# The end of attention reordered, one set of last sums, and small constants moved off VectorE

**Profile.** How to read it: one execution, slowest core, us unless ns; L and a number is a source line. 1 busy time by engine, 2 the same in 40 slices (tenths; PEclk the granted TensorE clock), 3 DMA queues, 4 the chain that set the end, 5 groups by cost and what they waited for, 6 DMA issues and landing times. The chain is left out here.

```text
span 245.4 us, 3744 instructions
## 1 busy us (share of the span) xinstructions
PE 232.4 (95%) x1018; PEld 166.7 (68%) x1018; DVE 181.1 (74%) x332; ACT 176.4 (72%) x670; POOL 99.6 (41%) x149
## 2 busy tenths in 40 slices
PE   7999999999998999999999979989989788999995
PEld 5756869788885666765658648644646675888884
DVE  0865785799977987768895898898568568886631
ACT  4857987788896999869985577676552766986522
POOL 1000373242000798964479994868990102000000
PEclk9999999999999999999999999999999999999999
DMA  6999500000000000000590000062980920000000
GB/s 199 394 370 351 169 0 1 3 1 0 1 3 0 1 0 1 0 3 0 151 342 0 1 3 0 0 216 94 337 255 8 347 96 3 0 0 0 3 0 21
DMA packets 18724, 20.71 MB, mean 84 GB/s; under 512 B 2048, under 2 KB 17168, under 8 KB 18320
## 3 DMA queue, kind: packets, MB, share of 16 engines
q1 hardware_dynamic: 18560, 20.22, 24.9%
q10 hardware_dynamic: 144, 0.26, 0.3%
HBM read 20.35 MB, written 0.13 MB: 83 GB/s over the span
## 5 line engine op out<-in xcount | busy, mean ns | idle before, releaser
L477 POOL TENSOR_TENSOR p_sum<-p_sum,sT 128x512 f32<-128x512 f32 x50 | 66.3, 1326 | 16.3 <-ACT sT L915 10.0
L655 PE MATMUL bank<-sT,ctx_sb 128*128 128x512 f32 x128 | 58.2, 596 | 0.9 <-ACT sT L915 0.9
L955 ACT ACTIVATE bank<-bank 128x128 f32<-128x128 f32 x192 | 51.6, 271 | 6.8 <-PE bank L544 6.5
L915 ACT ACTIVATE sT<-sT 128x1024 f32<-128x1024 f32 x31 | 33.2, 1073 | 14.9 <-DVE sT L1190 14.8
L1167 DVE TENSOR_TENSOR bank<-sT,bank 128x512 f32<-128x512 f32 x52 | 36.2, 696 | 8.5 <-ACT sT L901 7.1
L655 PEld LDWEIGHTS bank<-sT,ctx_sb 128*128 128x128 f32 x128 | 23.4, 189 | 25.8 <-issue 20.7
L901 ACT ACTIVATE sT<-bank,rk 128x128 f32<-128x128 f32 x120 | 33.6, 384 | 6.6 <-PE bank L544 6.4
L1190 DVE TENSOR_TENSOR sT<-sT,bank 128x1024 f32<-128x1024 f32 x31 | 37.2, 1214 | 0.0
L955 ACT ACTIVATION_READ_ACCUMULATOR bank<-bank 128x1 f32 x192 | 37.1, 193 | 0.0
L542 PE MATMUL bank<-u_hi,ctxT_hi 128*128 128x512 f32 x64 | 27.2, 425 | 2.8 <-DVE sT L1149 2.8
L542 PE MATMUL bank<-wk_hi,ctxT_hi 128*128 128x512 f32 x60 | 28.3, 471 | 0.0
(11 more groups left out here) (178 smaller groups left out, 383.9 us busy)
## 6 DMA issues: line engine op xcount, KB each, us to landing
dww<-in_L_ffn_down_proj SPq DMA_DIRECT2D x2, 1792.0 KB, 10.0
guw<-in_L_ffn_gate_proj SPq DMA_DIRECT2D x4, 672.0 KB, 6.3
guw<-in_L_ffn_up_proj SPq DMA_DIRECT2D x4, 672.0 KB, 7.6
wq_sb<-in_L_xattn_Wq SPq DMA_DIRECT2D x1, 2048.0 KB, 10.2
wo<-in_L_xattn_Wo SPq DMA_DIRECT2D x1, 2048.0 KB, 17.9
ctx_sb<-in_ctx SPq DMA_DIRECT2D x4, 256.0 KB, 4.5
wv<-in_L_xattn_Wv SPq DMA_DIRECT2D x1, 1024.0 KB, 12.4
w_in_sb<-in_L_attn_W_in SPq DMA_DIRECT2D x1, 1024.0 KB, 21.1
```

The costliest lines, as they stand in the source:

```text
L477: ins = nc.gpsimd.tensor_tensor(out=acc[:, :], in0=p[:, 0, :] if t == 1 else acc[:, :], in1=p[:, t, :], op=ALU.add)
L655: nc.tensor.matmul(c_home(g)[:, :], ctx_sb[:, kt, :], sT[g % 2][:, kt, :], start=(kt == 0), stop=(kt == KT - 1)).then_inc(c_done, 1)
L915: nc.scalar.activation(two, two, ACT.Exp).then_inc(p_ready, 2)
L955: last = nc.scalar.activation(kj, kj, ACT.Square, accum_out=ssq[:, g, j, t:t + 1])
```

**Old kernel.**

| | before |
|---|---|
| median of 3 runs | 247.6 us (247.43 to 247.69) |
| the profiled execution, and its span | 247.15 us, 245.4 us |
| PE, DVE, ACT, POOL busy | 232.4, 181.1, 176.4, 99.6 us |
| PE's granted clock | full in all 40 slices |
| last products with the context end | 188.5 us |
| `x2T` there, gated block's products start | 197.7 us |
| first product of the experts starts | 207.3 us |

**Computes.**

```python
# cross attention, on layernorm(x)
q, k, v = (x @ Wq), (ctx @ Wk), (ctx @ Wv)          # 16 heads of 128
scores = einsum(rmsnorm(q, gq), rmsnorm(k, gk)) / sqrt(128)
x = x + (softmax(scores) @ v) @ Wo
# gated block, on layernorm(layernorm(x)) with gamma and beta
z, gate = split(xn @ W_in.T)                        # 512 each
h = z * sigmoid(clip(z)) * softmax(-dt) * silu(clip(gate))
x = x + h @ W_out.T                                 # and the block's own input
# experts, on layernorm(x): 4 of 16 by the router
x = x + sum(top_w * (silu(x @ gate_proj) * (x @ up_proj)) @ down_proj)
```

**Modification.** Four things. The last group's two sets of sums become one: DVE adds `p_sum` to `p_odd` ahead of PE's one product by ones, so that PE no longer makes a set of sums between the last four products with the context, and DVE no longer adds two sets. In the end of attention ACT makes the high half of expert 1 and loads the Sigmoid table behind the last exponential, ahead of `leave_ctx`, and DVE makes the low half of expert 1 after the last slot, ahead of the last sums (both halves stood in slot 54). PE makes all turns of `W_in` behind `into_out`, and the second turn of `W_out` behind the turns of `xn2`. The scaling of gamma moves from DVE in slot 41 to GpSimd between two groups' key norms. The softmax over `dt` moves from slots 40 to 44 to slots 9 and 12, with its loads in the first queue of loads and its buffer at another place.

```diff
-    E_AT = (SLOTS - 6, SLOTS - 4)
+    E_AT = SLOTS - 6
-    dt_sb = at("dt_sb", [P, DI], 38)
+    dt_sb = at("dt_sb", [P, DI], 113)
 sync:
             sp.dma_start(gcol[:, 1:2], ...)
+            sp.dma_start(dt_sb[:, :], dt... .to_broadcast([P, DI])).then_inc(ld_dt, 16)
+            for n in range(DI // P):
+                sp.dma_start(dt_c[:, n:n + 1], ...).then_inc(ld_dt, 16)
...
             sp.wait_ge(k_done, G * KT)
-            sp.dma_start(dt_sb ...)  and the four of dt_c
 gpsimd:
             for g in range(3):
                 norms(g)
+                if g == 1:
+                    pool.wait_ge(ld_gb, 64)
+                    pool.tensor_scalar(out=gamma_c[:, :], in0=gamma_c[:, :], scalar1=(1.0 + EPS) ** -0.5, scalar2=0.0,
+                                       op0=ALU.mult, op1=ALU.add).then_inc(gamma_ready, 1)
 tensor:
             def over_last_keys():
-                pe.wait_ge(p_odd_seq, KT - P_SUM - 1)
+                pe.wait_ge(p_odd_seq, KT - P_SUM)
                 for j in range(GH):
-                    last = nc.tensor.matmul(sum_home(G - 1)[:, GH + j:GH + j + 1], p_odd[...], ones[:, :], ...)
+                    last = nc.tensor.matmul(sum_home(G - 1)[:, j:j + 1], p_odd[...], ones[:, :], ...)
...
-                        if m == G * KT - 2:
-                            over_keys(G - 1)
                         times_ctx(m)
...
             over_last_keys()
             values(G - 1)
-            turn_w_in(0)
             into_out(G - 1)
-            for n in (1, 2, 3):
+            for n in range(4):
                 turn_w_in(n)
             pe.wait_ge(ld_wout, 16)
-            for n in range(2):
-                turn_w_out(n)
+            turn_w_out(0)
             pe.wait_ge(ln_ready, 2)
             for a in range(DA):
                 nc.tensor.transpose(x_bank[a][:, 0:T], xn2[:, P * a:P * a + P], ident[:, :]).then_inc(xT_turned, 1)
+            turn_w_out(1)
 scalar:
+                if s == 9:
+                    act.wait_ge(dt_neg, 1)
+                    ... the two exponentials of dt, as before in slot 43
...
-                if s in E_AT:
-                    gate_up_high(E_AT.index(s))
-                if s == G * UNITS + 11:
-                    ... the two exponentials of dt
+                if s == E_AT:
+                    gate_up_high(0)
...
+            nc.scalar.preload_act_table(ACT.Sigmoid)
+            gate_up_high(1)
             for n in range(2):
                 leave_ctx(G - 1, n * HALF, n * HALF + HALF)
...
-            for n in range(2):
-                w_in_out(n)
-            nc.scalar.preload_act_table(ACT.Sigmoid)
-            for n in (2, 3):
+            for n in range(4):
                 w_in_out(n)
 vector:
+                if s == 9:
+                    ... dt's minimum (a reduction), as before in slot 40
+                if s == 12:
+                    ... dt's reciprocal and scaling, as before in slot 44
...
             def over_sums(g):
                 dve.wait_ge(sum_done, g + 1)
-                total = sum_home(g)
-                if g == G - 1:
-                    total = rs[:, GH * g:GH * g + GH]
-                    link(nc.vector.tensor_reduce(out=total, in_=sum_home(g)..., axis=AX.X, op=ALU.add))
-                nc.vector.reciprocal(out=rs[:, GH * g:GH * g + GH], in_=total).then_inc(rs_ready, 1)
+                nc.vector.reciprocal(out=rs[:, GH * g:GH * g + GH], in_=sum_home(g)).then_inc(rs_ready, 1)
...
+                if cu == G * UNITS - 1:
+                    dve.wait_ge(p_summed, G)
+                    dve.wait_ge(p_odd_seq, KT - P_SUM - 1)
+                    nc.vector.tensor_tensor(out=p_odd[:, :], in0=p_odd[:, :], in1=p_sum[(G - 1) % 2][:, :],
+                                            op=ALU.add).then_inc(p_odd_seq, 1)
...
-                if s == G * UNITS + 9:
-                    dve.wait_ge(ld_gb, 64)
-                    nc.vector.tensor_scalar(out=gamma_c[:, :], in0=gamma_c[:, :], ...).then_inc(gamma_ready, 1)
...
-                if s in E_AT:
-                    gate_up_low(E_AT.index(s))
+                if s == E_AT:
+                    gate_up_low(0)
+            gate_up_low(1)
             over_sums(G - 1)
```

More of the change, by code:

```diff
@@ L119, in perceiver_layer @@
     voT = at("voT", [D, GH, T], 36)
-    dt_sb = at("dt_sb", [P, DI], 38)
-    dt_c = at("dt_c", [P, DI // P], 42.5)
+    dt_sb = at("dt_sb", [P, DI], 113)
     EXPERTS = ((0, 6), (6, 10), (10, E))
@@ L152, in perceiver_layer @@
     ident = tiny("ident", [P, P])
+    dt_c = tiny("dt_c", [P, DI // P])
     x_sb = tiny("x_sb", [T, DM])
@@ L224, in sum_home @@
     def sum_home(g):
-        return bank[1][:, 0:GH] if g < G - 1 else bank[2][:, DM:DM + 2 * GH]
+        return bank[1][:, 0:GH] if g < G - 1 else bank[2][:, DM:DM + GH]
     def y_count(g, j):
@@ L358, in _ @@
             sp.dma_start(gcol[:, 1:2], gk.rearrange("(p a) -> p a", a=1)).then_inc(ld_g, 16)
+            sp.dma_start(dt_sb[:, :], dt.rearrange("(a e) -> a e", a=1).to_broadcast([P, DI])).then_inc(ld_dt, 16)
+            for n in range(DI // P):
+                sp.dma_start(dt_c[:, n:n + 1], dt[P * n:P * n + P].rearrange("(p a) -> p a", a=1)).then_inc(ld_dt, 16)
             sp.dma_start(rw_sb[:, :], router_w).then_inc(ld_rw, 16)
@@ L368, in _ @@
             sp.wait_ge(k_done, G * KT)
-            sp.dma_start(dt_sb[:, :], dt.rearrange("(a e) -> a e", a=1).to_broadcast([P, DI])).then_inc(ld_dt, 16)
-            for n in range(DI // P):
-                sp.dma_start(dt_c[:, n:n + 1], dt[P * n:P * n + P].rearrange("(p a) -> p a", a=1)).then_inc(ld_dt, 16)
             load_experts(sp, 0)
@@ L666, in over_keys @@
                                             start=True, stop=True)
-                if g < G - 1:
-                    last.then_inc(sum_done, 1)
+                last.then_inc(sum_done, 1)
             def over_last_keys():
-                pe.wait_ge(p_odd_seq, KT - P_SUM - 1)
+                pe.wait_ge(p_odd_seq, KT - P_SUM)
                 for j in range(GH):
-                    last = nc.tensor.matmul(sum_home(G - 1)[:, GH + j:GH + j + 1], p_odd[:, T * j:T * j + T], ones[:, :],
+                    last = nc.tensor.matmul(sum_home(G - 1)[:, j:j + 1], p_odd[:, T * j:T * j + T], ones[:, :],
                                             start=True, stop=True)
@@ L885, in before_scores @@
                         emptied(U0 + n, flat(u_hi[:, 4 * n:4 * n + 4, :]))
+                if s == 9:
+                    act.wait_ge(dt_neg, 1)
+                    nc.scalar.activation(dt_sb[:, :], dt_sb[:, :], ACT.Exp, bias=dstat[:, 0:1], scale=-1.0,
+                                         accum_out=dstat[:, 1:2]).then_inc(dt_exp, 1)
+                    nc.scalar.activation(dt_c[:, :], dt_c[:, :], ACT.Exp, bias=dstat[:, 0:1], scale=-1.0).then_inc(dt_exp, 1)
                 if s == 15:
@@ L1111, in before_scores @@
                     emptied(WK0 + n, flat(wkT[:, 4 * n:4 * n + 4, :]), pre_bank[(WK0 + n) % 2][:, :])
+                if s == 9:
+                    dve.wait_ge(ld_dt, 16 * (1 + DI // P))
+                    nc.vector.tensor_reduce(out=dstat[:, 0:1], in_=dt_sb[:, :], axis=AX.X,
+                                            op=ALU.min).then_inc(dt_neg, 1)
+                if s == 12:
+                    dve.wait_ge(dt_exp, 2)
+                    link(nc.vector.reciprocal(out=dstat[:, 2:3], in_=dstat[:, 1:2]))
+                    nc.vector.tensor_scalar(out=dt_c[:, :], in0=dt_c[:, :], scalar1=dstat[:, 2:3], scalar2=None,
+                                            op0=ALU.mult).then_inc(dtw_ready, 1)
                 if s in (10, 11):
@@ L1208, in over_sums @@
                 dve.wait_ge(sum_done, g + 1)
-                total = sum_home(g)
-                if g == G - 1:
-                    total = rs[:, GH * g:GH * g + GH]
-                    link(nc.vector.tensor_reduce(out=total, in_=sum_home(g).rearrange("p (two h) -> p h two", two=2),
-                                                 axis=AX.X, op=ALU.add))
-                nc.vector.reciprocal(out=rs[:, GH * g:GH * g + GH], in_=total).then_inc(rs_ready, 1)
+                nc.vector.reciprocal(out=rs[:, GH * g:GH * g + GH], in_=sum_home(g)).then_inc(rs_ready, 1)
             def add_head(h):
```

**Effect.** New time over old: 0.9842, so faster.

The changed kernel takes 243.93 us (median of 4, 243.83 to 244.19) against 247.64 us before (median of 4, 247.43 to 248.84); the ratio is 0.9842, 95% interval 0.9809 to 0.9874.

The account below looks back on a forecast made before the run. PE was taken to bound the kernel almost everywhere, at full clock, so its idling and needless work count. From 247.6 us, less 1.1 (gamma) and 2.5 (end), plus 0.3 (dt), it predicted 244.3 us, range 242.9 to 245.8.

Parts of the forecast that it names:

- Gamma, 1.1 us foretold: Middle: DVE's scaling of gamma takes 1.20 us and PE idles 1.34 us for it; on GpSimd it meets slack, gaining 1.1 us.
- dt, 0.3 us charged: Prologue: dt's exponential of 0.71 us falls on an ACT a little behind PE, costing 0.3 us; no gain in the middle.
- The end, 2.5 us foretold: End of attention to the gated block's products: 1.8 us up to the second normalization, 0.6 to 0.7 us behind it.
- the first part: Up to the second normalization: earlier exponentials, one set of sums fewer and a later turn of W_in bring it 1.8 us sooner.
- the turn of W_in that no longer stands ahead of the output products: Ahead of the output products on PE: without this turn there, another 0.3 us goes.
- the second part: From xn2 to the gated block's products: turns of xn2 ahead and an earlier table load give 0.6 to 0.7 us more.
- the move of its two halves out of slot 54: Last slots: without expert 1's halves the last exponentials come sooner and PE's 0.68 us of idling goes.
- the dropped set of sums: End of attention on PE: the first set of sums goes, saving some 0.8 of its 0.95 us.
- The strongest way to slower: End: DVE's addition waits for GpSimd's last sum, some 4 us late; sums 1.9 us later, time 248.2 us; slower given 0.05.

**Why the prediction was right in its sum, and where a step was wrong.**

The main cause of the 3.7 us is the end of attention, where expert 1's halves, the table's load and the turns were reordered and two sets of sums became one: changed alone it took the kernel from 247.81 to 245.41 us, and in its trace 2.64 us out of the stretch from the last maximum to the gated block's products. Gamma is the other part: its scaling moved alone from DVE to GpSimd gave 246.76 us, 1.05 less. Moving the softmax over dt gave nothing: with it put back alone, the changed kernel took 243.83 against 243.93 us.

- **Gamma, 1.1 us foretold**, as PE would no longer wait for DVE's scaling of two columns. Right. The stretch from the first scores to the scores behind gamma's old place is 1.11 us shorter (96.43 against 97.54 us), and PE's wait for DVE there fell from 1.34 to 0.20 us; 0.13 us of this was lost again by the turn of the last group's maximum. Why two columns took DVE 1.20 us was not said; a run with the same instruction in the prologue, in a pause of GpSimd's, showed it at 0.15 us with the time at 246.6 us.
- **dt, 0.3 us charged** because its exponential of 0.71 us would fall on an ACT that runs a little behind PE in the prologue. Wrong step. From the products with Wq to the first scores the traces before and after both take 32.47 us, and the changed kernel with dt put back 32.53, so ACT's exponentials there cost PE nothing. The 0.83 us that the changed kernel's trace does lose lies ahead of them, in the start of the Wq products, and that start scatters from 13.43 to 15.37 us among traces without the move. The term should have been about zero.
- **The end, 2.5 us foretold.** Right in size: 2.77 us in the traces, 1.96 up to `xn2`, the output of the second normalization (1.8 foretold), and 0.81 from there to the gated block's products (0.6 to 0.7 foretold). In the first part, PE reaches the last products 0.84 us sooner (0.68 foretold) and its sums another 1.04 (0.8 foretold); the turn of W_in that no longer stands ahead of the output products gave 0.19 (0.3 foretold), and 0.11 was lost behind them. That the second part hangs on the table's load and the turns is confirmed by the run with these put back: 1.25 us more.
- **What the move of expert 1 is worth.** The prediction gave the move of its two halves out of slot 54 the 0.68 us that PE idled ahead of the last products, and counted 0.8 us for the dropped set of sums by itself. This step was wrong in how it split the gain. With the halves alone put back, at full clock, the kernel took 246.49 to 246.94 us, at least 2.6 us more: PE idled 0.60 us at that place and 1.56 us more ahead of the sums, which came 0.72 us later than the two sets before (24.71 against 23.99 us from the turn of the last maximum). The dropped set of sums is paid for with an addition on DVE that stands behind the last slot's work in DVE's order; it comes in time only because DVE was freed of the wait for ACT's half of expert 1 (2.41 us) and of its own half (1.57 us) there. In the changed kernel it ends 0.15 us before PE needs it. That the total still came out near the forecast is in part luck: the two steps are one, and only together worth what was counted for them apart.
- **The strongest way to slower** was that PE waits for DVE's new addition, because GpSimd's last sum comes some 4 us late. The wait is the right one, the source the wrong one. GpSimd's sums ended at 184.1 us in the changed kernel, 1.4 us ahead of the addition. With expert 1 put back the addition was late, and GpSimd had ended 3.8 us ahead of it: there it was DVE's own order. The price of 1.9 us does not follow from the rows either: GpSimd ended at 184.6 us in the kernel before, and 4 us more with an addition of 0.69 us ends at 189.3, some 0.9 us behind the old last sums.

The median is 0.4 us below the forecast: 0.3 from dt's term and 0.27 from the end, less the 0.12 by which the middle fell short of 1.1, make 0.45. What the move of expert 1 gives with the two sets of sums kept was not run, so the share of each stays open. What putting a part back costs (2.6 us for expert 1, 1.25 for the table and the turns) adds up to more than the 2.8 us of the end, because neither run restores the old order: the first is left with DVE's addition and its 0.72 us, the second with all four turns of W_in behind the output products, where before one stood ahead of them.

**What to carry to other kernels.**

Work that fills gaps of one engine is free only as long as nothing that another engine waits for stands behind it in program order: both halves of expert 1 in an earlier slot cost 2.6 us because subtractions, exponentials and the addition that PE waits for stood behind them. When work moves from one engine to another (a set of sums from PE to an addition on DVE), look at what stands ahead of it in its new engine's order, and change both together. A tiny operation with an absurd duration (1.20 us for two columns) may be held up by what another engine does meanwhile, as here: a place where that engine is still (0.15 us) gave as much as another engine did (246.6 against 246.76 us).

**What the runs showed of the hardware.**

PE's clock fell in some executions, and one trace shows where. In the profiled execution with gamma alone moved, the gated block's products took 5.44 us instead of 3.81. The windows of that run (busy time of PE, weight load, DVE, ACT and GpSimd, each with its count of instructions, then PE's granted clock, DMA's share and GB/s), and its timeline of PE:

```profile
194.00:198.40 4.40, 2.29 (x18) 1.60 (x15) 2.65 (x9) 4.23 (x7) 1.07 (x2) 1.00 1.09 375
198.40:201.00 2.60, 2.52 (x12) 2.55 (x13) 0.99 (x3) 1.50 (x5) 0.00 (x0) 0.53 0.08 28
201.00:204.00 3.00, 2.92 (x22) 2.72 (x21) 1.67 (x5) 1.20 (x3) 0.00 (x0) 0.84 0.00 0
204.00:206.00 2.00, 1.18 (x5) 0.76 (x5) 1.93 (x6) 1.34 (x2) 0.00 (x0) 1.00 0.00 0
```

```profile
198.48 5.44 PE L770 MATMUL bank<-x2T,w_inT 128*128 128x128 f32 x32 [0.59 <-DVE x2T L1296]
```

Ahead of the fall PE had been busy 2.29 of 4.40 us, waiting for the W_in copies and `x2T`; then the granted clock was 0.53, near the lower level of 1.2 GHz, and 1.63 us were lost. The kernel before has the same sparse stretch (PE busy 2.29 of 4.40 us ahead of the gated block's products), and its trace shows no fall, so the stretch does not bring it each time; 3 of 14 executions of it had a mean clock of 0.993. With expert 1 put back 7 of 10 executions had 0.992 or 0.993, and took 247.34 to 248.23 us, and no trace shows at which place; the changed kernel's four all had 0.999 or 1.0.

A table load cost what its row shows. The Trainium skill, page "ScalarE: Activation LUTs", section "What ACT_TABLE_LOAD costs", gives about 1283 ns for the load, which the traces have as 1.28 us, and about 2.66 us for a switch with a drain counted in. With the load put back between ACT's copies, the copy before ended at 191.99 us and the next started 0.02 us behind the load (192.00 + 1.28, then 193.30), so here the measured price is the load alone.

Some of DVE's additions of two inputs were slower beside GpSimd's. In the changed kernel two additions into `p_odd` took 2.36 us from 180.59 us on, a mean of 1.18, while GpSimd was summing; the one at 185.52 us, behind GpSimd's last sum, took 0.69. So DVE, freed of expert 1, paid part of the gain back: the five additions ahead of the new one took 4.92 us there, and 3.64 us with expert 1 put back, when all but the first started at the end of GpSimd's sums or behind it; that first one, at 182.08 us, took 0.68 although GpSimd was summing, so it is not each addition that loses.
